# One pool of PSUM banks, four query stacks and rewritten engine orders in a cross-attention and FFN kernel

**Profile.** The page is one execution under the profiler, slowest core; times in us unless marked ns, Lnnn a source line. Parts: engine busy times, 40 slices in busy tenths (PEclk is TensorE's granted clock), DMA queues, the critical chain, the costliest instruction groups (busy, mean ns, idle before and its releaser), DMA issues.

```text
span 235.7 us, 6725 instructions
## 1 busy us (share of the span) xinstructions
PE 204.8 (87%) x2448; PEld 164.7 (70%) x2448; DVE 139.7 (59%) x284; ACT 122.1 (52%) x281; POOL 97.0 (41%) x180
## 2 busy tenths in 40 slices
PE   3279674987998998999889999999999999899990
PEld 2157442765777777877667887887878988687980
DVE  3866786477896586867844378678700630346224
ACT  4475230377787766756844477766661047203300
POOL 8573899750125156282005224402470340173202
PEclk9999996599999999999965799999999999999999
DMA  6698664100002620000640000000000000001001
GB/s 183 179 381 220 144 165 105 36 6 3 5 7 64 163 54 3 6 5 22 161 117 1 3 4 7 4 6 6 24 1 3 22 27 3 0 3 45 0 0 46
DMA packets 15935, 13.15 MB, mean 56 GB/s; under 512 B 2848, under 2 KB 15520, under 8 KB 15904
## 3 DMA queue, kind: packets, MB, share of 16 engines
q1 hardware_dynamic: 14864, 12.73, 18.8%
q10 hardware_dynamic: 1040, 0.01, 0.2%
HBM read 5.13 MB, written 1.05 MB: 26 GB/s over the span
## 4 chain that ended last, share of the span: by engine, by line
PE 69%; POOL 7%; DVE 7%; SPq 4%; issue 4%; ACT 4%; DMA 3%; POOLq 0%; DVEq 0%; ACTq 0%
PE ps_bg L742 25%; PE ps_bg L844 11%; PE ps_st L768 11%; PE ps_bg L892 10%; PE ps_bg L736 7%; PE ps_s L757 4%; SPq L364 4%; ACT probs L552 2%; POOL x2n L311 2%; DVE ang L606 1%; DMA qstack<-mT 1%; POOL rstd L392 1%; DMA pos_sb<-in_fside_BxSx 1%; POOL xn L311 1%; DVE by_sin L650 1%
## 5 line engine op out<-in xcount | busy, mean ns | idle before, releaser
L666 DVE TENSOR_REDUCE mneg<-ps_s 128x2 f32<-128x512 f32 x128 | 82.2, 684 | 33.2 <-PE ps_s L757 32.4
L552 ACT ACTIVATE probs<-ps_st 128x512 f32<-128x512 f32 x128 | 71.2, 593 | 24.3 <-PE ps_st L768 24.0
L768 PE MATMUL ps_st<-qstack,kstack 32*128 32x128 f32 x512 | 48.2, 296 | 4.1 <-ACT probs L552 2.2
L768 PEld LDWEIGHTS ps_st<-qstack,kstack 32*128 32x128 f32 x512 | 37.4, 195 | 18.1 <-issue 13.0
L757 PE MATMUL ps_s<-kstack,qstack 30*128 30x256 f32 x256 | 36.3, 344 | 3.4 <-DVE mneg L666 1.8
L844 PE MATMUL ps_bg<-probs,vaug 128*32 128x128 f32 x1024 | 35.9, 284 | 0.1
L742 PE MATMUL ps_bg<-x2nT,up 128*128 128x128 f32 x256 | 33.5, 288 | 1.2 <-ACT moe L578 1.0
L742 PEld LDWEIGHTS ps_bg<-x2nT,up 128*128 128x128 f32 x256 | 31.4, 200 | 2.9 <-ACT moe L578 1.2
L844 PEld LDWEIGHTS ps_bg<-probs,vaug 128*32 128x32 f32 x1024 | 27.4, 113 | 3.5 <-issue 0.7
L892 PE MATMUL ps_bg<-down,inner 128*128 128x256 f32 x128 | 28.9, 380 | 0.0
L447 POOL TENSOR_SCALAR mnat<-mneg 128x8 fp32r<-128x8 f32 x32 | 6.6, 207 | 52.9 <-DVE mneg L666 52.4
(11 more groups left out here) (90 smaller groups left out, 247.1 us busy)
## 6 DMA issues: line engine op xcount, KB each, us to landing
kstack<-hi_k SPq DMA_DIRECT2D x16, 128.0 KB, 2.5
qstack<-hi_q SPq DMA_DIRECT2D x12, 128.0 KB, 2.5
up<-in_L_ffn_up_w SPq DMA_DIRECT2D x1, 1024.0 KB, 7.0
down<-in_L_ffn_down_w SPq DMA_DIRECT2D x1, 1024.0 KB, 9.2
kstack<-lo_k SPq DMA_DIRECT2D x8, 128.0 KB, 2.6
qstack<-mT SPq DMA_DIRECT2D x64, 4.0 KB
result<-fin SPq DMA_DIRECT2D x8, 128.0 KB, 1.7
x_sb<-in_x SPq DMA_DIRECT2D x3, 256.0 KB, 6.8
```

Of the source, the lines that this page charges most:

```text
L552: act.activation(probs[M % NPROBS][:, i, :, :, :], ps_st[k % NST][:].rearrange("p (s t n) -> p s t n", s=2, t=T), ACT.Exp, scale=SCALE).th ...
L666: dve.tensor_reduce(mneg[M % NNEG][:, i, :], ps_s[k % NS][:].rearrange("p (s k) -> p s k", s=2), AX.X, ALU.max, negate=True).then_inc(s_fr ...
L768: return pe.matmul(ps_st[ST_NO[M, i] % NST][:, at:at + P], kstack[b % 2][strip(i), 2 * m + s, tile(k)], qstack[b % 2][strip(i), 2 * m + s, ...
```

**Timings so far.**

| what | value |
|---|---|
| device time, median of 3 runs | 232.65 us (231.01 to 232.68) |
| span of the profiled execution (the page gives no other time of it) | 235.7 us |
| PE busy | 204.8 us (87%) |
| DVE busy | 139.7 us (59%) |
| ACT busy | 122.1 us (52%) |
| POOL busy | 97.0 us (41%) |

**Computes.**

```python
# x (4,256,256), ctx (4,256,128), pos (4,256,2)
q = rope(layernorm(x) @ Wq, pos)          # per head: 8 wide, two angles for each of two positions
k, v = split(ctx @ Wkv);  k = rope(k, pos)
x = x + softmax(q k^T / sqrt(8)) v @ Wout + bout
h = layernorm(x)
scale = sum(top_k(h @ gate_w, 2))          # per token
y = relu(h @ up_w)**2 @ down_w + (h @ expert_weight) * scale
x = x + normalized(y) * gamma + beta
```

**Patch.**

**PSUM** becomes one list of eight banks. Each item of PE_ORDER carries the banks that it uses behind an @ (one digit for each unit), and before it TensorE waits until the last user of just that bank has been read.

**Stacks.** There are four q stacks, one for each sequence, so only the k copies of sequences 2 and 3 wait for older scores. The copies are single items (sc, six for k or q) placed freely in SP's list, and four of q.0.0's are issued by ACT. The maxima lie in rows 14 and 30 of a strip, so sM is one transfer in place of two.

**The head.** The sine writes its table already spread (the spr copies go). The positions, x of tile 0 and Wq are issued by ACT. The fill of k stack 0 moves from POOL to ACT. up, down, expert and the vectors are loaded behind the first copies. k and q have buffers of their own for the rotation. `id.n` puts n transposes of the identity (results unused) on TensorE: 55 in all, before the first scores.

**The rest.** Orders are written anew: Q.2, xT.3 and Q.3 come between the early bursts (after B.2, B.4 and B.6), FFN items are spread over the steps, all second norms (nm2) and ten of the sixteen squares run on DVE (before: one and two). `fin` is written over x_sb and stored from there.

```diff
-    NS, NST, NBG = 3, 3, 2
-    MROW = Q - 2
+    NBANK = 8
+    MROW = 14
+    WARM = 7
...
+    BANK, TURN, used = {}, {}, [0] * NBANK
+    for e, banks in zip(pe_order, banks_of(PE_ORDER)):
+        for unit, bank_no in zip(units_of(e), banks, strict=True):
+            BANK[unit], TURN[unit] = bank_no, used[bank_no]
+            used[bank_no] += 1
...
-        qstack = [sb(f"qstack{i}", [P, G, N], f32r) for i in range(2)]
+        qstack = [sb(f"qstack{i}", [P, G, N], f32r) for i in range(B)]
...
         def bg(e):
-            return ps_bg[TURN[e] % NBG]
+            return ps[BANK[e]]
...
         def emptied(ins, e):
-            return ins.then_inc(bg_free[TURN[e] % NBG], 1)
+            return ins.then_inc(bank_free[BANK[e]], 1)
...
+        def to_stack(eng, e, waited):
+
+            w, b, c = e[1], e[2], e[-1]
+            high = c < 4
             n = cols(e)
...
+            if (e[1:-1], high) not in waited:
+                waited.add((e[1:-1], high))
+                eng.wait_ge((hi_ready if high else lo_ready)[job(e[:-1])], 1)
+                eng.wait_ge(const[at], 1)
+                if b >= len(stacks):
+                    eng.wait_ge(st_full, max(ST_NO[M, i] for M in range(T * NM * (b - 1)) for i in range(HG)) + 1)
+            source = (hi if high else lo)[w]
+            eng.dma_start(stacks[at][2 * copy + half::8, :, n].bitcast(f32), source[:, half, n].bitcast(f32))\
+                .then_inc(k_sent[b] if w == "k" else q_sent[b, e[3]], 16)
...
-                    for part in range(2):
-                        sp.dma_start(qstack[b % 2][MROW + part::Q, 2 * m:2 * m + 2, tile(t)].bitcast(f32),
-                                     mT[M % 2][2 * HG * part:2 * HG * (part + 1), :].bitcast(f32))\
-                            .then_inc(m_sent[M % 2], 16)
+                    sp.dma_start(qstack[b][MROW::Q // 2, 2 * m:2 * m + 2, tile(t)].bitcast(f32), mT[M % 2][:].bitcast(f32))\
+                        .then_inc(m_sent[M % 2], 16)
...
+                elif what == "stackk":
+                    act.activation(kstack[e[1]][:], ones[:].unsqueeze(2).broadcast_to((P, G, N)), ACT.Copy)\
+                        .then_inc(k_const[e[1]], 1)
...
             def begin(e):
-                k = TURN[e]
-                if k >= NBG:
-                    pe.wait_ge(bg_free[k % NBG], k // NBG)
+                if TURN[e]:
+                    pe.wait_ge(bank_free[BANK[e]], TURN[e])
...
+                elif what == "id":
+                    for _ in range(e[1]):
+                        pe.transpose(ps[WARM][:, 0:P], ident[:], ident[:])
```

More of the change, by code:

```diff
@@ L17 @@
[L17 to L21, removed]
@@ L138, in xattn_ffn_kernel, with units_of @@
-    TURN, FULL = {}, {}
+            units += [("S", k // 2, 2 * ((k + 1) % 2) + r) for r in range(2)]
+        return units
+    def units_of(e):
+        if e[0] == "B":
+            return burst_units(e)
+        return [] if e[0] in ("dnb", "id") else [("dn",) + e[1:]] if e[0] == "dna" else [e]
+    BANK, TURN, used = {}, {}, [0] * NBANK
[3 more added lines that the diff above has]
+            used[bank_no] += 1
@@ new lines, in jobs_before, with tiles_of @@
+    def jobs_before(e):
+        return [j for j in JOBS[e[1]] if j[1] == e[2] - 1]
+    NTH, counted = {}, {}
+    for e in dve_order + act_order + pool_order:
+        NTH[e] = counted.setdefault(e[0], 0) + 1
+        counted[e[0]] += 1
+    def tiles_of(e):
+        if e[0] in ("rs2", "rs3"):
+            return e[1], e[1] + 1
+        b, p = e[1], e[2]
+        return (p, p + 1) if b == 0 else (T * b, T * (b + 1))
+    BN_AT = {}
+    for k, e in enumerate(dve_order):
+        if e[0] in ("bn1", "bn2", "bn3"):
+            for u in range(*tiles_of(e)) if e[0] == "bn1" else (e[1],):
+                BN_AT[int(e[0][2]) - 1, u] = (k, u)
@@ L223, in xattn_ffn_kernel @@
         y = [sb(f"y{i}", [P, D]) for i in range(2)]
[L224 to L228 removed]
+        ps = [bank(f"ps{i}") for i in range(NBANK)]
         ld_x = {(b, p): sem(f"ld_x{b}{p}") for b in range(B) for p in range(len(tokens_of(b)))}
@@ L305, in square, with squared, square_done, square_wait @@
+        def squared(u, j):
+            return square_ready[j][u % 2], u // 2 + 1
+        def square_done(eng, u, j):
+            eng.wait_ge(*squared(u, j))
+        def square_wait(eng, u):
             if u >= 2:
                 filled(eng, ("dn", u - 2))
-            h = whole[j][:]
-            eng.tensor_tensor(inner[u % 2][:, 4 * j:4 * j + 4, :], h, h, ALU.mult).then_inc(square_ready[j], 1)
+        def order_wk(eng, copy):
+            eng.wait_ge(ld_wkv, 16)
+            for half in range(2):
+                to = wk_rows[:, half, :].rearrange("p (i a g) -> p i a g", i=HG, a=4)
+                of = wkv[:, 0:D].rearrange("p (i g a x) -> p i a g x", i=HG, g=G, a=4)[..., half]
+                copy(to, of).then_inc(wk_ready, 1)
@@ L310, in norm, with order_wq @@
+        def order_wq(eng, copy):
+            eng.wait_ge(ld_wq, 16)
+            for k in range(KC):
+                for half in range(2):
+                    to = wq_rows[:, k, half, :].rearrange("p (i a g) -> p i a g", i=HG, a=4)
+                    of = wq[:, k, :].rearrange("p (i g a x) -> p i a g x", i=HG, g=G, a=4)[..., half]
+                    copy(to, of).then_inc(wq_ready, 1)
         def norm(eng, to, source, i, u):
@@ L365, in _ @@
+                if str(what).startswith("ld"):
+                    load(sp, e)
+                elif what == "sc":
+                    to_stack(sp, e, waited)
                 elif what == "sM":
@@ L397, in _ @@
                 if what == "ident":
+                    pool.memset(ones[:], 1.0).then_inc(ones_ready, 1)
                     link(pool.memset(neg_half[:], -0.5))
```

507 lines of the change are left out of this document (243 added, 264 removed).

**Predicted.** TensorE was taken to bound nearly all: waiting until 40.68 us, losing pieces, then dense. Start 31.5 + work 167.2 + lost (4 + 1.5 + 1.5 + 2) + end 7.1 = 214.8 us span, times 0.987 giving 212; range 203 to 222.

**Outcome.** The kernel now needs 5.8% less time.

| | median | runs | against the kernel before (95% interval) |
|---|---|---|---|
| before | 232.67 us | 231.01 to 236.03, 4 runs | 1 |
| after | 219.54 us | 217.96 to 221.27, 4 runs | 0.942 (0.935 to 0.949) |

The change takes 5.8% off. Forecast were 212 us and a range of 203 to 222. The profiled execution of after has a span of 218.5 us and took 220.33; the device time is 1.85 us above the span here.

A forecast was written before the change was run, and what follows sets the result against it.

The forecast's parts named there:

- The refill: Stacks' refill for sequence 3, where 8.0 us were lost before: 1.5 us lost now, bounds 0 and 8.
- The rival of the fixed banks: Each of 58 full bursts waits about 0.64 us for its named bank: 37 us lost, time 242, chance 0.06.
- Start of the transposed scores: First transposed scores (B.1.7) at 31.5 us instead of 40.68, bounds 29.5 and 37; gain 9.2 us.
- 0.6 and a flight of 1.64: First maxima transfer, sM.0: SP reaches it at 29.3, issue 0.6 and flight 1.64 us, landing at 31.5.
- the upper bound of 37: Latest start of the transposed scores, if sM.0 or q.0.1 lands only behind the 2 MB of up and down.
- At full clock it ends some 1 us sooner: K.0 in the head, 1.91 us before, ends some 1 us sooner if identity transposes raise TensorE's clock, else 0.
- Eight banks and early fillers: B.1.7 to B.18.24: eight free banks and Q.2, Q.3, xT.3 filling gaps; 28.0 us of work plus 4 lost.
- 2.6 + 6.2: TensorE's time lost before in 40.68 to 46.31 and 46.31 to 72.05; upper bound for the early stretch's loss.
- The rival of the clock: TensorE waits in MT.1 and its clock falls to half once more: 7 us more, 219 us, chance 0.22.
- The 5 us that I put down as lost: TensorE's loss after the early steps: 1.5 up to the refill, 1.5 at it, 2 for the FFN at the end.
- The factor 0.972: Multiplier on summed item prices, from 91.00 us busy against 93.6 priced; turns 172.0 into 167.2 us of TensorE work.
- Span times 0.987: Conversion of the forecast profiled span, 214.8 us, to 212, from the earlier median being 0.987 of its profiled span.

The follow-up runs named there:

- e4_two_qstacks: Changed kernel with two query stacks instead of four, high and low part of q double-buffered, copies of images 2 and 3 in blocks: 221.88 us, 0.950 to before.
- e10_sorted: Changed kernel with ScalarE and VectorE reading banks in TensorE's filling order from MT.1 to dna.3, bank numbers kept: 238.75 us, 1.021 to before.
- e13_sorted_lru: e10_sorted with new bank numbers: from B.5.11 each unit takes the bank whose last user stands earliest in TensorE's list; 233.58 us, 0.997 to before.
- e8_hiq_late: Changed kernel with a second buffer for q's high part and later loads of up, down and expert: 216.88 us, 0.935 to before.
- e12_best: Changed kernel with a second buffer for q's high part, and up, down, expert and vectors loaded ahead of mT.1: 218.43 us, 0.944 to before.
- e1_noid: Changed kernel with all 55 identity transposes taken out: 220.34 us, 0.945 to before.
- e2_hiq: Changed kernel with a second buffer for q's high part, in the dead table of sines: 217.08 us, 0.929 to before.
- e11_parted: e10_sorted with banks divided into three for S, three for ST, two for all else: 262.85 us, 1.128 to before.

**Why the prediction was right, and where it was not.**

**What held.** Faster, by dense work behind a shorter head; the time within the range. That the span is off by only 3.7 us is partly luck: the head and the early stretch are 11.2 us too long, the rest is 7.5 too short. The first k copy came at 14.45 (14.1 forecast), the first scores at 23.36 (22.5), DVE's first copy took 0.39 us in place of 3.44 (no run shows why it was long before). The refill, for which I took 1.5 us, costs nothing: no wait over 0.4 us in 138.75, and e4_two_qstacks shows that it is the four stacks that did it, not the single transfer of sM, which it keeps. The rival of the fixed banks did not come, but e10_sorted and e13_sorted_lru show that its mechanism is real: with an order of reading for which the numbers were not made it costs 0.3 us a burst, half the price I gave it. The kernel escapes it because numbers and reading order belong together.

**Start of the transposed scores: +3.6.** The step that failed is "0.6 and a flight of 1.64": SyncE was at mT.0 within 1 us of the time forecast, but the flight was 4.78. I had named the cause, as the upper bound of 37, and took the low end because mT.0 would be issued when half of the two loads had passed. They had, and more: up landed in 5.2 us (7.0 in the earlier trace rows), down in 7.8, both ahead of mT.0's issue. What had piled up behind them was still in flight, the three vectors above all, to which the forecast gave the time of their issues and nothing for their flight: 1.7 us of the flight are theirs, 1.3 the loads' (e8_hiq_late, e12_best). The 1.64 itself was for 4 KB.

**Identity transposes: right on the clock and on the first k copy, not seen in the time.** "At full clock it ends some 1 us sooner" is what happened (1.03 for 2.08), and it moved the first k copy by 1.2 us, where the forecast had 1. But e1_noid, without them, has the first scores at 23.49 and the same time within its interval. (Four of the 55 stand between the first score bursts, not ahead of them.)

**Eight banks and early fillers: +7.6.** "So it loses at least 0.7; at most what it loses now, 2.6 + 6.2. I take 4" mis-sized the stretch: TensorE lost 11.6 us over the 28.0 of work. With two buffers for q's high part it is 32.43 in e2_hiq (4.4 lost, in its shortest run) and 33.59 in e4_two_qstacks (5.6), so the 4 was near for what I had looked at, banks and ScalarE's sum. What I had not looked at is `sent_before`: pulling Q.2 and Q.3 in between the early bursts makes hi.q.2.0 wait for copies of q.1, the last of which SyncE issues at 46.78 and 47.36 and which land at 49.75, and all exponentials behind it in ScalarE's list wait too. That and the half clock from 36.6 and from 50.3 are the loss.

**The rival of the clock came true, by another door.** It gave 219 us for one more fall after a wait for mT or MT.1; there were three falls in the profiled run, one of them ahead of the first ST burst, and the time is 219.54: that the numbers agree is luck. The link that I had named (xb.0 waiting for the vectors ahead of mh.1) is there, 1.49 us at 32.65, but MT.1 came at 35.97, right behind B.1.7, without a wait. The rule of the Trainium skill ("TensorE: Matmul & The Clock Gate", section "A second HAM failure mode: psum-queue depth-cycling") says that cycling through PSUM banks, with TensorE idle for a moment each time, brought the clock down. Cycling alone does not do it here: the pool cycles through eight banks for 138.75 us at a clock of 1.00 with 2.47 us idle, and the falls lie behind waits for copies, for mT.0 and for ScalarE. Where the banks make TensorE wait, in e11_parted (20.8 us idle behind x2T.0), the clock is 0.92 on average, which agrees with the rule's idle moments.

**The rest: -5.5 and -2.0.** The 5 us that I put down as lost between x2T.0 and the end were 2.47, and the work 136.28 us busy for 139.2 forecast. The end is a misreading: I took 228.63 for the end of the last product before, but matmuls of the last dnb run to 230.32 in that trace, so the end was 5.4 us before, and is 5.06 after. The factor 0.972 comes of the same cut: up to 230.32 TensorE is busy 92.69 us, for prices of 93.6, which would make it 0.99 and the forecast work longer, not shorter.

**The scale.** Span times 0.987 took 2.8 us off, since the profiled run before, 235.7 + 1.85 = 237.5 us, was at the upper end of what that kernel takes (230.5 to 237.3 in the later runs). The profiled run after is an ordinary one (220.33 for a median of 219.54, runs of 217.96 to 221.27), so this step added error to a span that was 3.7 too low; without it the forecast would have been 214.8 + 1.85 = 216.7.
